# Statistics used later, lag coefficients made while rows load, a second tap of v given to ScalarE and DMA

**Profile.** The page is one execution under the profiler, slowest core; times in us unless marked ns, Lnnn a source line. Parts: engine busy times, 40 slices in busy tenths (PEclk is TensorE's granted clock), DMA queues, the critical chain, the costliest instruction groups (busy, mean ns, idle before and its releaser), DMA issues.

```text
span 1219.6 us, 16086 instructions; the slowest of 8 cores (1214.8 to 1219.6 us)
## 1 busy us (share of the span) xinstructions
PE 1178.7 (97%) x6412; PEld 985.2 (81%) x6412; DVE 973.2 (80%) x1126; ACT 590.8 (48%) x1008; POOL 134.2 (11%) x245
## 2 busy tenths in 40 slices
PE   7999959999999999999999999999999999999998
PEld 5878847777777777777777777777789999999998
DVE  1566673898899898998998999987875687777887
ACT  4422233647466666574656655744121343433355
POOL 2010102001010101010101010100200111111100
PEclk9989989999999999999999999999999999999999
DMA  9999982566566756665757565635948988888524
GB/s 239 245 228 260 246 209 68 142 162 158 153 149 181 171 160 163 167 163 148 168 163 170 160 163 154 132 101 111 287 143 239 267 249 243 254 258 256 189 115 165
DMA packets 44170, 225.57 MB, mean 185 GB/s; under 512 B 6940, under 2 KB 8197, under 8 KB 28054
## 3 DMA queue, kind: packets, MB, share of 16 engines
q0 software_dynamic: 20704, 119.95, 39.4%
q1 hardware_dynamic: 23148, 101.54, 28.7%
q10 hardware_dynamic: 244, 3.06, 0.8%
HBM read 147.10 MB, written 77.41 MB: 184 GB/s over the span
## 4 chain that ended last, share of the span: by engine, by line
PE 76%; DMA 11%; DVE 7%; ACT 4%; issue 1%; SPq 0%; POOL 0%; ACTq 0%; DVEq 0%
PE banks L767 38%; PE banks L1028 15%; DMA v_sum_a<-in_x 10%; PE banks L969 9%; PE banks L783 8%; DVE lags L1155 2%; DVE v_sum_b L1089 1%; DVE v_sum_a L1089 1%; PE banks L842 1%; DMA x_turned_raw<-in_x_tiles 1%; ACT x_turned L1398 1%; ACT v_last_tap L1463 1%; DVE x_turned L1075 1%; PE banks L890 1%; ACT x_moving L1398 1%
## 5 line engine op out<-in xcount | busy, mean ns | idle before, releaser
L767 PE MATMUL banks<-x_moving,x_turned 128*128 128x480 f32 x3072 | 757.8, 402 | 1.0 <-ACT x_moving L1398 1.0
L767 PEld LDWEIGHTS banks<-x_moving,x_turned 128*128 128x128 f32 x3072 | 581.1, 190 | 157.6 <-issue 65.3
L1089 DVE SCALAR_TENSOR_TENSOR v_sum_a<-v_rows_a,v_dw,v_sum_a 96x1024 f32<-96x1024 f32 (+2 forms) x168 | 272.9, 1647 | 32.9 <-ACT v_sum_a L1459 29.9
L1089 DVE SCALAR_TENSOR_TENSOR v_sum_b<-v_rows_b,v_dw,v_sum_b 96x1024 f32<-96x1024 f32 (+1 forms) x161 | 271.5, 1710 | 24.7 <-ACT v_sum_b L1459 21.9
L1584 ACT ACTIVATE y<-banks,bias_all 128x128 f32<-128x128 f32 x384 | 109.3, 367 | 162.0 <-PE banks L1028 162.0
L1327 DVE TENSOR_TENSOR bands<-constants,spread 128x264 f32<-128x264 f32 x384 | 143.3, 428 | 2.5 <-PE banks L1028 1.4
L783 PE MATMUL banks<-v_x,w_fold 96*96 96x512 f32 x256 | 131.5, 594 | 3.4 <-ACT v_rows_a L1437 2.7
L969 PE MATMUL banks<-out_w,v_in 97*128 97x128 f32 x1016 | 119.2, 275 | 0.6 <-DVE x_even L1285 0.6
L969 PEld LDWEIGHTS banks<-out_w,v_in 97*128 97x128 f32 x1016 | 116.1, 192 | 0.7 <-issue 0.7
L1437 ACT ACTIVATE v_rows_b<-banks,v_bias 96x512 f32<-96x512 f32 x64 | 46.9, 732 | 135.0 <-PE banks L783 135.0
L1398 ACT ACTIVATE x_turned<-x_turned 128x256 fp32r<-128x256 f32 (+1 forms) x128 | 73.2, 621 | 75.1 <-DVE x_turned L1075 75.0
(11 more groups left out here) (229 smaller groups left out, 658.8 us busy)
## 6 DMA issues: line engine op xcount, KB each, us to landing
x_turned_raw<-in_x_tiles SPq DMA_DIRECT2D x64, 576.0 KB, 6.7
v_x<-in_x POOLq DMA_DIRECT2D x48, 768.0 KB, 11.7
v_in<-v SPq DMA_DIRECT2D x32, 768.0 KB, 7.4
v<-v_last_tap POOLq DMA_DIRECT2D x31, 768.0 KB, 9.7
x_in<-in_x_blocks SPq DMA_DIRECT2D x24, 768.0 KB, 10.1
out<-y POOLq DMA_DIRECT2D x72, 256.0 KB, 6.7
v<-v_sum_a POOLq DMA_DIRECT2D x16, 768.0 KB, 8.0
v<-v_sum_b POOLq DMA_DIRECT2D x16, 768.0 KB, 8.1
```

Of the source, the lines that this page charges most:

```text
L767: ins = nc.tensor.matmul(bank(k)[:, 0:LAGN], xt[:, slot, start:start + 128], xm[:, first:first + 5, p * C:(p + 1) * C], start=(r == 0 and ...
L1089: return nc.vector.scalar_tensor_tensor(made, rows, v_dw[:, t:t + 1], made, ALU.mult, ALU.add)
```

**Timings so far.**

| what | value |
|---|---|
| median of 3 runs | 1224.36 us (1223.04 to 1226.52) |
| the profiled execution | 1221.39 us, span 1219.6 us |
| TensorE busy | 1178.7 us (97%) |
| VectorE busy | 973.2 us (80%) |
| ScalarE busy | 590.8 us (48%) |
| TensorE at L799 (first statistics), waiting for VectorE's st | 12.6 us, once |
| v_x loads, issue to landing | 11.7 us, 48 of 768 KB |
| v_last_tap stores, issue to landing | 9.7 us, 31 of 768 KB |
| v_sum stores that add, issue to landing | 8.0 and 8.1 us, 16 each of 768 KB |

**Reference program.**

```python
# x: (8, 96, 256, 256), one image per core
# layer 0
xn  = group_norm(x, 32 groups)
qkv = depthwise3x3(conv1x1(xn, qkv_w), qkv_dw_w)      # 288 channels
q, k, v = split(qkv);  q, k normalized over all 65536 pixels
attn = softmax(q @ k.T * hd**-0.5)                    # 6 heads, 16 x 16 each
x = x + conv1x1(attn @ v, proj_w)
# layer 1
xn = group_norm(x, 32 groups)
pooled = mean(xn);  h1 = sigmoid(batch_norm(pooled @ w1.T))
weight = (h1 @ w2.T + b2).reshape(96, 3, 3)           # per image
x = x + depthwise3x3(xn, weight) + bias
```

**Change tried.** EARLY goes from 94 to 111 and V_FIRST from 105 to 122; the statistics of x are taken from block 8 on, one load per 3.15 blocks. Nine of the 13 lag coefficients are made ahead of block 0, in place of the warming matmuls, and the others after blocks 0 to 3; they use banks 6 and 7 in turn, VectorE takes them out, and their taps are loaded on ScalarE's queue. In each unit of v but the last, ScalarE also makes tap 7, into the same buffer v_last_tap once tap 8 is stored, and GpSimd's queue adds it in DRAM; VectorE adds six taps. In the last stage the parts of the second statistics come after half a unit, one unit earlier, and a chunk's last column block is added first, with a semaphore of its own.

```diff
-STATS_STEP = 2.6
-EARLY = 94
-V_FIRST = 105
-COEF_STEP = 4
+STATS_FROM = 8
+STATS_STEP = 3.15
+EARLY = 111
+V_FIRST = 122
+COEFS_FIRST = 9
-FUSED = 7
+FUSED = 6
 def coefs_after(block):
+    return [COEFS_FIRST + block] if COEFS_FIRST + block < NL else []
 def stats_after(block):
-    return [i for i in range(NU) if int(i * STATS_STEP) == block]
+    return [i for i in range(NU) if STATS_FROM + int(i * STATS_STEP) == block]
-PE_STATS = {0: "v_quad", 2: "x1_squares", 3: "means1", 5: "hidden", 6: "dynamic", 7: "turned", 8: "spread"}
+PE_STATS = {(0, 1): "v_quad", (1, 1): "x1_squares", (2, 1): "means1", (4, 1): "hidden", (5, 1): "dynamic",
+            (6, 1): "turned", (7, 0): "spread"}
...
 # GpSimd: stores of v
+            def last_tap_store(u):
+                pool.wait_ge(v_last_made, u + 1)
+                pool.dma_start(rows_of(u), v_last_tap[:, :]).then_inc(v_last_stored, 16)
+            def late_tap_store(u):
+                pool.wait_ge(v_late_made, u + 1)
+                pool.wait_ge(v_last_stored, (u + 1) * 16)
+                pool.dma_start(rows_of(u), v_last_tap[:, :], accum_op=ALU.add).then_inc(v_late_tap_stored, 16)
+            def v_store(u):
+                pool.wait_ge(v_tap, taps_done(u + 1))
+                if u < LATE:
+                    pool.wait_ge(v_late_tap_stored, (u + 1) * 16)
+                    pool.dma_start(rows_of(u), v_sum[u % 2][:, :], accum_op=ALU.add).then_inc(v_stored[u % 2], 16)
-            for u in range(2, NU):
-                v_load(u)
-                v_store(u - 2)
+            for u in range(LATE):
+                if u + 2 < NU:
+                    v_load(u + 2)
+                last_tap_store(u)
+                if u >= 1:
+                    v_store(u - 1)
+                late_tap_store(u)
 # TensorE
-            for row in range(HALO + 2):
-                pe.wait_ge(xm_written, row + 1)
-                for _ in range(WARM):
-                    nc.tensor.matmul(small[:, 0:LAGN], xm[:, 0, 0:128], xm[:, 0, 0:LAGN], start=True, stop=True)
+            for d in range(COEFS_FIRST):
+                lag_coefs(d)
...
-                    pe.wait_ge(mixed_taken, halves_done("unit", (k + 1) * CU))
+                    if k + 1 < CHUNKS:
+                        pe.wait_ge(mixed_taken, halves_done("unit", (k + 1) * CU - 1))
+                        pe.wait_ge(bottom_taken, (k + 1) * 2)
+                    else:
+                        pe.wait_ge(mixed_taken, halves_done("unit", NU))
 # VectorE
+            def keep_coefs(d):
+                dve.wait_ge(setup_pe, d + 1)
+                half = 0.5 if d == 0 else 1.0
+                room = bank(coef_bank(d))
+                nc.vector.tensor_scalar(coef_first[:, d, :], room[0:C, 0:2 * QK], half, None, ALU.mult)
+                nc.vector.tensor_scalar(coef_v[:, d, :], room[0:C, 2 * QK:2 * QK + C], half, None,
+                                        ALU.mult).then_inc(setup_taken, 1)
             for row in range(HALO, FIRST_ROWS):
+                for d in range(3 * (row - HALO), 3 * (row - HALO) + 3):
+                    keep_coefs(d)
                 low_half(row)
 # ScalarE
+            eng.dma_start(taps[:, :], dw_t).then_inc(lag_taps_loaded, 16)
+            def late_tap(u):
+                eng.wait_ge(v_last_stored, (u + 1) * 16)
+                nc.scalar.activation(v_last_tap[:, :].rearrange("c (j n) -> c j n", j=UB), pairs_of(vb[u % 2], 1, 1),
+                                     ACT.Identity, scale=v_dw[:, TAPS - 2:TAPS - 1]).then_inc(v_late_made, 1)
             def v_keep(n):
...
+                if p == 1 and u >= 1:
+                    late_tap(u - 1)
                 if p == UP - 1:
                     v_begin(u)
...
                 if u < LATE:
                     if u >= 1:
-                        eng.wait_ge(v_last_stored, u * 16)
+                        eng.wait_ge(v_late_tap_stored, u * 16)
                     nc.scalar.activation(v_last_tap[:, :].rearrange("c (j n) -> c j n", j=UB), pairs_of(vb[u % 2], 1, 2),
```

More of the change, by code:

```diff
@@ L75 @@
 FIRST_ROWS = 5
-WARM = 6
 BLOCKS = BH * PHASES
@@ L132, in coefs_after @@
 def coefs_after(block):
-    return [block // COEF_STEP] if block % COEF_STEP == COEF_STEP - 1 and block // COEF_STEP < NL else []
+    return [COEFS_FIRST + block] if COEFS_FIRST + block < NL else []
 def stats_after(block):
-    return [i for i in range(NU) if int(i * STATS_STEP) == block]
+    return [i for i in range(NU) if STATS_FROM + int(i * STATS_STEP) == block]
 def pairs_after(block):
@@ L222, in edge_rows_out @@
     return first, (q + 1) * CU * U - 2 + 2 * (q == CHUNKS - 1)
-PE_STATS = {0: "v_quad", 2: "x1_squares", 3: "means1", 5: "hidden", 6: "dynamic", 7: "turned", 8: "spread"}
-DVE_STATS = {0: "v_quad", 2: "x1_squares", 3: "scale", 6: "dynamic", 7: "turned", 8: "spread"}
-ACT_STATS = {3: "std1", 5: "gate"}
+PE_STATS = {(0, 1): "v_quad", (1, 1): "x1_squares", (2, 1): "means1", (4, 1): "hidden", (5, 1): "dynamic",
+            (6, 1): "turned", (7, 0): "spread"}
+DVE_STATS = {(0, 1): "v_quad", (1, 1): "x1_squares", (2, 1): "scale", (5, 1): "dynamic", (6, 1): "turned",
+             (7, 0): "spread", (7, 1): "bands"}
+ACT_STATS = {2: "std1", 4: "gate"}
 TAP_LAGS = [(LAGS.index((dx, dy)), (1 - dy) * 3 + 1 - dx) for dx, dy in ((0, 0), (0, 1), (1, -1), (1, 0), (1, 1))]
@@ L469, in build, with coef_bank @@
         T_BANK, V_BANK = 6, 7
+        def coef_bank(d):
+            return (T_BANK, V_BANK)[d % 2]
         ident_loaded = sem("ident_loaded")
@@ L484, in build @@
         xv_loaded = [sem(f"xv_loaded_{n}") for n in "ab"]
+        v_late_made, v_late_tap_stored = sem("v_late_made"), sem("v_late_tap_stored")
         v_made, v_kept, v_halo, v_begun, v_tap = (sem("v_made"), sem("v_kept"), sem("v_halo"), sem("v_begun"),
@@ L497, in build @@
         pads, pad_zeros, xe_zeros = sem("pads"), sem("pad_zeros"), sem("xe_zeros")
-        mixed, mixed_taken = sem("mixed"), sem("mixed_taken")
+        mixed, mixed_taken, bottom_taken = sem("mixed"), sem("mixed_taken"), sem("bottom_taken")
         v_edge_taken = sem("v_edge_taken")
@@ L504, in build @@
         ye_begun, ye_tap, ye_stored = sem("ye_begun"), sem("ye_tap"), sem("ye_stored")
-        SETUP_DMAS = 9
+        SETUP_DMAS = 8
         ZEROS = 8
@@ L562, in _ @@
                              (b_2[:, :], b2), (b_out[:, :], bias), (v_dw[:, :], dw_v),
-                             (bn_in[:, :], bn), (taps[:, :], dw_t)):
+                             (bn_in[:, :], bn)):
                 sp.dma_start(dst, src).then_inc(setup_loaded, 16)
@@ L609, in _ @@
             first_x(0)
-            sp.wait_ge(v_last_stored, LATE * 16)
+            sp.wait_ge(v_late_tap_stored, LATE * 16)
             sp.dma_start(sel[:, :], select).then_inc(select_loaded, 16)
@@ L638, in _ @@
                 nc.gpsimd.memset(zeros, 0.0).then_inc(setup_zeros, 1)
-            pool.wait_ge(raw_loaded[RAW_RING - 1], 16)
+            pool.wait_ge(raw_loaded[(FIRST_ROWS - 1) % RAW_RING], ((FIRST_ROWS - 1) // RAW_RING + 1) * 16)
             for i in range(NU):
@@ L648, in _ @@
             stats_done(pool)
[L650 to L653, removed]
             def v_load(u):
@@ L660, in v_load, with rows_of @@
                                    xv_loaded[u % 2], 16)
[L662 to L673, removed]
             v_load(0)
             v_load(1)
+            pool.wait_ge(coef_stored, 16)
+            for rows in vb:
+                nc.gpsimd.memset(rows[:, :, 0:WB:WB - 1, :], 0.0).then_inc(v_zeros, 1)
+            nc.gpsimd.memset(vb[0][:, 0, 1:1 + W, :], 0.0).then_inc(v_zeros, 1)
+            def rows_of(u):
+                return v_dram[:, u * UB:(u + 1) * UB, :].rearrange("c j n -> c (j n)")
+            def last_tap_store(u):
[11 more added lines that the diff above has]
+                else:
+                    pool.dma_start(rows_of(u), v_sum[u % 2][:, :]).then_inc(v_late_stored, 16)
             pool.wait_ge(dve_did, at(DVE_STEPS, "rect_rows_turned"))
@@ L744, in lag_coefs @@
                 if d == 0:
[L745 to L748, removed]
+                    pe.wait_ge(lag_taps_loaded, 32)
+                if d >= 2:
+                    pe.wait_ge(setup_taken, d - 1)
+                room = bank(coef_bank(d))
                 for half in range(2):
[L750 to L755, removed]
+                    nc.tensor.matmul(room[0:C, half * QK:(half + 1) * QK], taps[:, half * C:(half + 1) * C],
+                                     taps_lag[:, d, 0:QK], start=True, stop=True)
+                nc.tensor.matmul(room[0:C, 2 * QK:2 * QK + C], taps[:, QK:3 * C], taps_lag[:, d, QK:3 * C],
+                                 start=True, stop=True).then_inc(setup_pe, 1)
             def lag_products(r, p):
@@ L971, in unit @@
                     ins.then_inc(mixed, 1)
+                    if (u, h) in PE_STATS:
+                        stats_part(PE_STATS[u, h])
             def edge(q):
@@ L1034, in _ @@
                     unit(n)
```

(42 more changed lines are left out.)

**Outcome.** New time over old: 0.9905, so faster.

The changed kernel takes 1214.07 us (median of 4 executions, 1211.68 to 1240.06) beside 1224.86 us before. The ratio is 0.9905, 95% interval 0.9875 to 0.9934, so it is about 11 us faster. The execution of 1240.06 us ran with a lower granted clock on two cores: it is in the median of four, but not in the ratio, and the median of the other three is 1211.98 us.

A forecast was written before the change was run, and what follows sets the result against it. The prediction took transfers to bound the kernel in the first 165 us and TensorE after that. Its sum was 1224 - 12 (statistics) - 9 (coefficients) - 3 (last stage) = 1200 us, range 1189 to 1223 us.

The forecast's parts named there:

- Statistics, 12 us forecast: From 165 to 180 us: using the statistics 17 blocks later gives TensorE about 22 us of other work; gain 12 us.
- Coefficients, 9 us forecast: Ahead of block 0: nine coefficient products moved there start block 0 some 6 us later; net gain 9 us.
- v's taps, 0 us forecast: Units of v: two stores of about 7 us each, buffer chain 18 to 19 in 19.4 us; earns nothing itself.
- The premise that transfers bound the first 165 us: Start of the kernel: transfers bound it in the first 165 us, TensorE after that; no gain of its own.
- The premise that VectorE had to be relieved for the shorter unit: Units of v: six taps take 2.35 us off VectorE, allowing units of about 19.4 us instead of 20.1.
- The way to slower, 1275 us: v's units: stores 9 to 10 us each, chain 22, TensorE stalls 2.5 in 31 units; about 1275 us; slower 0.11.
- Last stage, 3 us forecast: Last stage: v's statistics a unit up and the earlier release at a chunk's end remove small gaps; 3 us.

**Why the prediction had the direction right and the size wrong.**

The prediction was 1200 us, 24 us faster; measured were 1214.07 us, 11 us faster. **The main cause of the gain is the later use of the first statistics: with them alone put back, the gain was gone (ratio 0.9998 to the kernel before, against 0.9905 with the change). Of some 27 us that the rest of the change brings, 16 are given back, above all by the second tap of v on ScalarE.** Taken apart by runs: with the second tap put back on VectorE the kernel took 1200.49 us (ratio 0.9798), so the tap on ScalarE cost 13 us. With the early coefficients put back in the loop as well it took 1197.05 us (0.9776), which is 3.4 us less.

The traces tell the same by stage. From the start of one block to that of another (medians of the eight cores), the change moved the time as follows: up to block 95, where the coefficients are, 2.3 us longer, forecast 9 shorter; from block 95 to block 105, where the kernel before waited for the statistics, 32.3 to 13.2 us, so 19 shorter, forecast 12; from there to block 511, where v is made, 6.4 us longer, and more on the slowest core, forecast 0; from block 511 to the end 2.0 us shorter, forecast 3. The two steps that failed are the one on the coefficients and the one on the buffer of v's taps.

- *Statistics, 12 us forecast: the right cause, sized too small.* TensorE had waited for loads that ran at a full DMA share. The forecast took the 12.6 us of the slowest core, and 2.5 us for the low clock behind them, and expected a few microseconds of wait to stay. On the eight cores the wait was 12.6 to 16.0 us, the nine blocks behind it took 15.6 us instead of 11.9, and with the fold 17 blocks later nothing of the wait is left. With the statistics alone put back, the wait was 13.8 us on the slowest core and the time 1222.79 us.
- *Coefficients, 9 us forecast: wrong in sign.* The step was that nine coefficients ahead of block 0, 1.1 us apart, put off block 0 by 6 us and cost nothing else. Block 0 was put off by 6.7 us (15.1 to 21.8), so that part was right. What it left out is the clock: the nine came 1.6 us apart, the first blocks took 2.77 us instead of 1.32, and block 5 started at 42.5 us where it had started at 22.9. Taking the coefficients out of the loop won most of that back, not all. The saving was also priced too high: 12.2 and 4.4 us are busy times of two rows that overlap, and a coefficient in the loop holds TensorE for about 1.0 us, so thirteen for some 13 us and not 16.6. Back in the loop, one per four blocks, they made block 112 start 6.1 us earlier and the kernel 3.4 us faster (1197.05 against 1200.49 us, both with seven taps). Putting 24 full matmuls ahead of the nine did not help (1219.12 us): the granted clock went to 0.50 at 18 to 21 us, during the nine, though TensorE was never idle. The Trainium skill, "TensorE: Matmul & The Clock Gate", section "What's actually happening", says that the default state is throttled and that activity releases the throttle. The trace agrees that the start is at the low level, but in the run with the full matmuls ahead the clock fell again while these small products ran back to back, with TensorE busy in 20.00 of 20 us.
- *v's taps, 0 us forecast: wrong, the largest miss in the time.* The step was the sum of the buffer's chain, 18 to 19 us in a unit of 19.4, as if fitting in the sum were enough. The sum itself was right: 7 and 7 us were forecast for the two stores, 5.0 and 8.8 us are the medians, and the chain is 17.8 us. But the buffer's waits sit in ScalarE's one queue, at fixed places, and a store that lands late holds up all that stands behind it. In one unit of the slowest core, with a store of 7.5 us, ScalarE waited 5.2 us, then came 3.6 us of row copies ahead of v_rows, and TensorE stood 3.5 us and ran at half its clock behind it. This happens in some units only, others on each core, and the slowest core sets the time: cores reached the last block from 827.9 to 839.3 us, without the second tap from 825.7 to 827.5 us. The time fell by 13 us when the second tap went back to VectorE, and by 8 us when only the wait in the middle of the unit was removed at the same bytes. In that run, the three cores on which ScalarE waited least for the buffer lost next to nothing against seven taps on VectorE (626.6 to 627.9 us for blocks 122 to 511, against 626.8), so the wait for the buffer is the cause, not the load. What makes one store land after 5 us and another after 7.5 stays open. The Trainium skill, "DMA: Bandwidth & Descriptors", section "Issuing engines are not separate DMA queues", says that transfers started by any engine interleave on the same 16 DMA engines. The traces agree: beside GpSimd's added store, the row loads that SyncE issues land after 9.3 us on the slowest core, where they took 6.7 us before and 5.8 us with the second tap put back on VectorE.
- *The premise that transfers bound the first 165 us: not after the statistics moved.* With the coefficients back in the loop TensorE ran 6.1 us ahead at block 112 and waited 0.6 us for the statistics; with 24 matmuls ahead of the nine it was 5.8 us late at block 5 and still 5.8 us late at block 112. TensorE itself set the time there.
- *The premise that VectorE had to be relieved for the shorter unit: false.* With seven taps in the shorter unit it was busy 94.74 of 100 us and TensorE 100.00 of 100. What the tap paid for was never short.
- *The way to slower, 1275 us: the right mechanism, far too large.* It took 9 to 10 us for each store and a stall in each of 31 units. The stores of tap 8 took 5.0 us in the median, only the adding ones 8.8, and TensorE's waits for v_rows came 9 times on the slowest core, 10.9 us in all, where with the second tap put back it waits 3 times and 2.0 us. The prediction named this path and still put it at nothing in its sum.
- *Last stage, 3 us forecast: about 2.* From the last block to the end it went from 373.2 to 371.3 us (median of the cores). No run put this part back alone.

**What to carry to other kernels.**

When a chain through one buffer runs through an engine that has other work in its queue, its sum against the period is not enough: look at where in that queue each wait stands, what falls due behind it, and how far the bottleneck engine is from it. Take the late transfers for this and not only the median one. Where all cores must finish, take the slowest core: what costs 6 us on the median core cost 12 on the latest. Relieve an engine only if the stage waits for it; 93% busy with nobody waiting is no reason to put work on the engine that hands over to the bottleneck. Price small matmuls that are moved to a place of their own at the clock that they will find and leave there, not at the cost that they had between large ones.

**What was not expected of the hardware.**

TensorE's granted clock fell to 0.50 while it was busy all of 20 us, in a run of matmuls of 9 rows by 96 columns of weights with 192 or 96 moving columns, after 24 full ones. It stayed there for 31 to 34 us, on all cores, through blocks of six full matmuls with one such coefficient after each; with one such coefficient between 24 full matmuls it stayed up.

A stall of 3.5 us in the v stage of one core was followed by half clock until 740.2 us. TensorE worked from 734.0 us on at that level, which is about another 3 us lost.
